# Earlier partial sums in product 1, one tile more of them, and the DMA transpose issued ahead of the ReLU

### What does this kernel compute?

```
# layer 1: y = ((1e-8 * ones) @ normalised((adj + adj.T) / 2)) @ x in form;
# the kernel forms it from sparse products with B = (adj != 0)
x = layernorm(x + L0(x, adj, adj))
x = layernorm(x + L1(x, adj, ...))                       # edge attention
# layer 3: 4 bit activations, 3 bit weights
s = relu(matmul(quant(x), quant(weight)) * scales)       # "support"
x = layernorm(x + matmul(adj / f, quant(s)) * f2)
x = layernorm(x + L3(x, adj, ...))                       # masked attention
```

### Which lines change?

Three things. In product 1, the first partial sum (tile 7) takes its first step right behind the first row block, and its second behind the second block, where tile 8 now begins too; the later fillers keep the number of steps per block, but each tile of them is one further, so that tile 12 gets a partial sum of 13 steps. For this the small matmul that turns r, and its copy out of bank 7, stand ahead of the first block. The third group of warm-up matmuls is 14 instead of 17. In product 2, `q_turned(m - 1)` stands ahead of `support(m - 2)` in ScalarE's queue.

Steps that are done before the stream ends, for tiles 7 to 12: 2, 4, 7, 10, 13, 0 before; 2, 2, 4, 7, 10, 13 after.

```diff
+SPLIT_WARM_UP = (40, 14, 14)
+
+RESIDENT = 7
+
+SPLIT_FILLERS = (((7, 0, 1, 0), (7, 1, 2, 1)),
+           ((8, 0, 2, 1),),
+           ((9, 0, 2, 2), (9, 2, 4, 3)),
+           ((10, 0, 2, 4), (10, 2, 5, 5), (10, 5, 7, 6)),
+           ((11, 0, 3, 7), (11, 3, 5, 8), (11, 5, 8, 9), (11, 8, 10, 10)),
+           ((12, 0, 3, 11), (12, 3, 5, 12), (12, 5, 8, 13), (12, 8, 13, 14)))
+
 WARM_UP = (40, 14, 17)
-
-RESIDENT = 7
-
 FILLERS = (((7, 0, 2, 1),),
            ((8, 0, 2, 2), (8, 2, 4, 3)),
            ((9, 0, 2, 4), (9, 2, 5, 5), (9, 5, 7, 6)),
...
-    part_sum = [...] + [qbuf]
+    part_sum = [...] + [qbuf, sbufs[0]]
...
                 if m == T - 1:
                     turned(2, 0)
+                if m and m - 1 < Q_BY_DMA:
+                    q_turned(m - 1)
                 if m >= 2:
                     support(m - 2)
-                if m and m - 1 < Q_BY_DMA:
-                    q_turned(m - 1)
...
             first_rows()
+            dve.wait_ge(S("r_psum"), 1)
+            dve.tensor_copy(r_turned, psum[0:T, HT - 1, 0:P]).then_inc(S("r_turned"), 1)
             v1_low(0)
             for k in range(1, T):
                 b_rows(k)
                 if k == 2:
-                    dve.wait_ge(S("r_psum"), 1)
-                    dve.tensor_copy(r_turned, psum[0:T, HT - 1, 0:P]).then_inc(S("r_turned"), 1)
+                    part_out(0)
                 v1_low(k)
...
-                for n, job in enumerate(FILLERS):
-                    if job[-1][3] == k - 1:
+                for n, job in enumerate(SPLIT_FILLERS):
+                    if n and job[-1][3] == k - 1:
                         part_out(n)
...
-            for count, (name, value) in zip(WARM_UP, (("ident_f", 1), ("first_half", 16), ("B_made", 1))):
+            for count, (name, value) in zip(SPLIT_WARM_UP, (("ident_f", 1), ("first_half", 16), ("B_made", 1))):
                 pe.wait_ge(S(name), value)
+                if name == "B_made":
+                    pe.wait_ge(S("r_made"), 1)
+                    pe.matmul(psum[0:T, HT - 1, 0:P], r, ident_f, start=True, stop=True).then_inc(S("r_psum"), 1)
                 for n in range(count):
                     pe.matmul(psum[:, 0, 0:2 * P], ident[:], mem.mean_matrix[:].bitcast(FP16), start=True, stop=True)
...
-                pe.wait_ge(S("r_made"), 1)
-                pe.matmul(psum[0:T, HT - 1, 0:P], r, ident_f, start=True, stop=True).then_inc(S("r_psum"), 1)
```

More of the change, by code:

```diff
@@ L223, in structured_split @@
     unread, fourth = (pair_b[:, 4 * b:4 * b + 4].rearrange("p k h d -> p (k h d)").bitcast(FP32) for b in range(2))
-    fillers = {job[0][0]: (n, job[-1][2]) for n, job in enumerate(FILLERS)}
+    fillers = {job[0][0]: (n, job[-1][2]) for n, job in enumerate(SPLIT_FILLERS)}
     qT = [pair_a[:, T - 2 + b, 0, :].rearrange("p (k c) -> p k c", c=P) for b in range(2)]
@@ L246, in structured_split @@
     qbuf, sbufs = carve(61440, [D], FP32), [carve(63488, [D], FP32)]
-    part_sum = [pair_b[:, 8 + n].rearrange("p h d -> p (h d)").bitcast(FP32) for n in range(T - K4 - 8)] + [qbuf]
+    part_sum = [pair_b[:, 8 + n].rearrange("p h d -> p (h d)").bitcast(FP32) for n in range(T - K4 - 8)] + [qbuf, sbufs[0]]
     r_row = carve(65536, [N], FP32)
@@ L392, in bank_free @@
         if s < 0:
-            return "part_sum", len(FILLERS)
+            return "part_sum", len(SPLIT_FILLERS)
         if s < SECOND + 3:
```

### Where does the old version spend its time?

One profiled execution on the slowest core, in us unless ns is written; L12 is line 12 of the kernel. 1 busy time (PEld: TensorE's weight loads), 2 busy tenths in 40 slices (PEclk: granted clock), 3 DMA queues, 4 the chain that ended last, 5 costly groups with the idle time before them and its releaser, 6 DMA issues.

```text
span 358.4 us, 5381 instructions; the slowest of 8 cores (355.9 to 358.4 us)
## 1 busy us (share of the span) xinstructions
PE 344.7 (96%) x1991; PEld 172.2 (48%) x1991; DVE 267.7 (75%) x557; ACT 160.0 (45%) x211; POOL 80.5 (22%) x147
## 2 busy tenths in 40 slices
PE   7889999999999999999999999999999999999893
PEld 5533444444444444434444444554545555765542
DVE  1577875459998757889998889987843787577884
ACT  3566655634115550556543434311453466533430
POOL 6242223220000002203311311125444612000101
PEclk9999999999999999999999999999999999999998
DMA  6999999999942585497666469428857720300001
GB/s 147 328 348 330 336 344 330 316 326 391 351 145 73 182 267 197 92 259 221 163 166 187 147 204 357 133 79 258 276 157 266 189 105 2 117 3 2 0 1 61
DMA packets 29055, 70.39 MB, mean 196 GB/s; under 512 B 10442, under 2 KB 11234, under 8 KB 26724
## 3 DMA queue, kind: packets, MB, share of 16 engines
q1 hardware_dynamic: 17140, 57.71, 49.4%
q10 hardware_dynamic: 10064, 6.03, 6.6%
q0 software_dynamic: 1824, 6.29, 5.9%
HBM read 50.87 MB, written 17.32 MB: 190 GB/s over the span
## 4 chain that ended last, share of the span: by engine, by line
PE 83%; DMA 7%; DVE 4%; POOL 2%; ACT 1%; SPq 1%; issue 1%; POOLq 0%; DVEq 0%; ACTq 0%
PE psum L1557 42%; PE psum L1538 11%; PE psum L1681 10%; DMA big<-in_adj 5%; PE psum L1591 4%; PE psum L1504 4%; DMA big<-arena 2%; PE psum L1741 2%; PE psum L1755 1%; PE psum L1793 1%; PE psum L1648 1%; DVE arena L1211 1%; PE psum L1934 1%; POOL small L602 1%; DVE small L1011 1%
## 5 line engine op out<-in xcount | busy, mean ns | idle before, releaser
L1557 PE MATMUL psum<-big 128*128 128x512 f16 x728 | 160.5, 379 | 0.0
L1557 PEld LDWEIGHTS psum<-big 128*128 128x128 f16 x728 | 70.8, 98 | 84.3 <-issue 0.2
L1538 PE MATMUL psum<-big 128*128 128x512 f16 x196 | 44.7, 379 | 1.6 <-DVE big L877 1.6
L559 POOL TENSOR_SCALAR small<-small 128x1 f32<-128x1 f32 x16 | 10.5, 657 | 104.4 <-DVE small L1012 104.3
L1538 PEld LDWEIGHTS psum<-big 128*128 128x128 f16 x196 | 18.5, 98 | 26.4 <-DVE big L877 5.2
L699 ACT ACTIVATE arena<-psum,small 128x512 f32<-128x512 f32 x15 | 10.3, 688 | 45.8 <-PE psum L1591 45.8
L1681 PE MATMUL psum<-big 128*128 128x512 f16 x128 | 29.4, 379 | 0.0
L877 DVE SCALAR_TENSOR_TENSOR big<-arena,small,big 128x512 f16<-128x512 f32 x16 | 12.0, 752 | 22.4 <-ACT big L648 22.4
L661 ACT ACTIVATE arena<-arena,small 128x2048 f32<-128x2048 f32 (+15 forms) x16 | 19.2, 1197 | 17.7 <-DVE arena L964 10.7
L654 ACT ACTIVATE big<-arena,small 128x512 f16<-128x512 f32 x16 | 11.4, 719 | 35.0 <-DVE arena L897 28.3
L648 ACT ACTIVATE big<-arena,small 128x512 f16<-128x512 f32 x16 | 11.5, 722 | 23.7 <-POOL small L541 23.7
(11 more groups left out here) (302 smaller groups left out, 509.2 us busy)
## 6 DMA issues: line engine op xcount, KB each, us to landing
arena<-in_adj SPq DMA_DIRECT2D x12, 1024.0 KB, 11.1
b_scratch<-big SPq DMA_DIRECT2D x16, 512.0 KB, 16.4
arena<-in_x SPq DMA_DIRECT2D x16, 256.0 KB, 11.5
big<-in_adj SPq DMA_DIRECT2D x4, 1024.0 KB, 11.5
x_scratch<-arena ACTq DMA_DIRECT2D x16, 256.0 KB, 4.3
v_scratch<-big SPq DMA_DIRECT2D x16, 256.0 KB
arena<-in_adj SPq DMA_DIRECT2D x3, 512.0 KB, 6.2
arena<-row_scratch SPq DMA_DIRECT2D x1, 1024.0 KB, 14.3
```

Source lines behind the costliest of these rows:

```text
L1538: last = pe.matmul(psum[:, j, :], B[:, k, j * P:(j + 1) * P], v1[:, k, h, :], start=(k == 0 and h == 0), stop=(k == T - 1 and h == 1), ski ...
L1557: last = pe.matmul(psum[:, bank(s), :], B[:, k, i * P:(i + 1) * P], v[:, k, h, :], start=(k == first and h == 0), stop=(k == T - 1 and h = ...
```

### What were the times without the change?

| | |
|---|---|
| time, median of 3 (lowest, highest) | 359.9 us (359.57, 360.37) |
| the profiled execution: time, span | 360.17 us, 358.4 us (cores 355.9 to 358.4) |
| PE busy (x1991) | 344.7 us, 96% |
| DVE busy (x557) | 267.7 us, 75% |
| ACT busy | 160.0 us, 45% |
| POOL busy | 80.5 us, 22% |
| chain that ended last | PE 83%, DMA 7%, DVE 4%, POOL 2% |
| granted TensorE clock of the cores | 0.997 to 0.999 |

### Did it help?

The edit cost 1.5% of the run time.

The changed kernel takes 365.6 us (median of 6, 365.35 to 367.16) against 359.7 us (median of 6, 359.29 to 360.64) of the kernel before: a ratio of 1.0153, 95% interval 1.0136 to 1.0171. It is 1.5% slower, and 2.0 us above the top of the predicted range. Executions in which the cores of a die ran longer at a lower granted clock are left out of every ratio here, and the trace of the last experiment, which has such a die, is read for times on the other die only.

The account below looks back on a forecast made before the run. TensorE was taken to bound the kernel, running without a pause from about 27 to 157 us. From 359.9 us, plus 3.3 for the later last v2 pair, minus 0.8 for the transpose, came 362.4; predicted 362.3 us, range 359.2 to 363.6.

Parts of the forecast that it names:

- The variance comes late and TensorE waits 1.0 us: Product 1: variance partial ready at 107.8 us, TensorE wants it at 106.8; product 1 ends 0.2 us later than before.
- Half a microsecond of slack for the last pair can't take a shift of 3.5 to 4.2 us: Last v2 pair shifts 3.45 to 4.15 us, to 138.0 to 138.7; TensorE passes there 3.0 to 3.7 us later.
- the sum: Whole kernel: 359.9 us, plus 3.3 for the later last v2 pair, minus 0.8 for the transpose wait, gives 362.4 us.
- the forecast of 362.4 us: Whole kernel: the time that 359.9 + 3.3 - 0.8 us gives; the stated prediction was 362.3 us.
- The transpose issued 1.5 us earlier removes a wait of 0.8 us: Product 2, ScalarE's reordered queue: transpose issued about 1.5 us earlier, when q16 is ready; should remove TensorE's 0.8 us wait.
- the minus 0.8: Product 2: the 0.8 us taken off the forecast time for TensorE's removed wait for a transpose.
- The other side: Idle pieces and loads absorb VectorE's shift, no new waits; gains 0.9 to 1.1 and 0.8 give 358.1 us; faster 0.17.
- The 0.9 us of matmuls: Behind the stream: two filler steps, four matmuls, move into early waits, so 0.86 us leaves that stretch.
- the 0.2 us more for a smaller early wait: Before the stream's end: a smaller early wait could raise the 0.86 us gain to at most 1.1 us.

Follow-up runs that it names:

- the last experiment: The changed kernel with ScalarE's two squaring passes of the third check moved behind the last v2 pair's high part; 363.3 us against 361.8 of the kernel before, ratio 1.0038.

### Why was the prediction wrong?

- **Main cause.** The change lengthens the work between the end of the stream and the end of tile 10 from 82 matmuls to 98. VectorE's chain starts from that tile, so it ran 2.7 us late at its start and 3.7 us late at its end on the slowest core (3.5 us at the start on the average of the eight). Its end is the last v2 pair, which the first tile of product 2 waits for. TensorE stood idle 3.5 us for that pair, and then, on five of eight cores, did its next 66 matmuls at a granted clock that had fallen, down to 0.50: 17.2 us instead of 14.4 on the slowest. With the same early steps given to tiles such that tile 10 again ended behind 82 matmuls, the ratio to the kernel before fell from 1.0153 to 1.0012.
- **"The variance comes late and TensorE waits 1.0 us": right.** 1.1 us. The trace of before held it: the variance was ready 5.0 us after VectorE started on tile 10.
- **"Half a microsecond of slack for the last pair can't take a shift of 3.5 to 4.2 us": right.** The pair was ready at 138.2 us (forecast 138.0 to 138.7), and TensorE passed there 3.3 us later than before (forecast 3.0 to 3.7; 3.9 us on the average of the eight cores). With ScalarE's two squaring passes moved behind the pair, the wait fell from 3.5 to 1.4 us and the ratio from 1.0153 to 1.0038.
- **The step that failed: the sum took TensorE's pace behind the wait as before.** It priced the idle time and not what the idle time does to the clock. With matmuls that nothing reads put into the wait, the pair came no earlier, but the clock stayed at full on all eight cores and the 66 matmuls took 14.4 us on each. The missing term measured 2.8 us on the slowest core, 2.6 us on the slowest of the profile with the old queue order, and 1.3 to 1.7 us on the other eight cores that fell in the two; 362.4 + 2.8 = 365.2 us, against 365.6 measured. That this sum closes so well is partly luck. With the extra matmuls in the wait the ratio to the kernel before was still 1.0123 (1.0094 to 1.0152), 364.2 us at 359.7, so the forecast of 362.4 us didn't come with a full clock either: the wait for a transpose, which the sum took off with 0.8 us, was back on four cores (0.6 to 1.0 us). Without that gain the sum is 363.2 us, at the lower end of that interval (363.1 to 365.2 us). What the fall costs the whole program stays open between two estimates, each with some 0.7 us of noise or more: putting matmuls into the wait took 1.1 us off (1.0153 to 1.0123) and brought 0.8 back for the transpose, which makes 1.9 us; moving the squaring passes took 4.1 us off (1.0153 to 1.0038), of which 2.1 are the shorter wait, and brought the same 0.8 back, which makes 2.8 us.
- **"The transpose issued 1.5 us earlier removes a wait of 0.8 us": the second step that failed.** With the queue order alone the ratio was 0.999 (0.9974 to 1.0007), and TensorE still waited 0.8 us on the same core. The transpose was issued 1.5 us earlier against TensorE's work, as forecast, but its issue took 2.7 us instead of 1.3, and it landed as late as before. The prediction took the landing to follow the issue. The DMA engines' share in that stretch was 99% before, and I take it that this is why; no run tried it by itself. In the changed kernel the wait vanished all the same, and with the old queue order as well. So the minus 0.8 was in the result by luck. Where the extra matmuls kept the clock up, the wait was back on four cores, so the slowed matmuls probably hid it, but this isn't shown: of the six cores whose clock held without them, in two profiles, only one waited, 0.5 us.
- **The other side, "the gains add up to 358.1 us": it didn't come even where both long waits were away.** The 0.9 us of matmuls had left the stretch behind the stream; of the 0.2 us more for a smaller early wait nothing is seen, as the stream ended at 80.8 us on the average of the eight cores in both kernels. But with the early steps given to tiles such that tile 10 ended as before, TensorE arrived earlier at the last v2 pair and waited 0.4 to 1.5 us there. VectorE's chain, with 0.7 us more in it for the added partial sum of tile 12, sets that point, and the gain ends in front of it.

### What carries over to other kernels?

Before work of the busiest engine is moved to fill its gaps, look at which tile another engine's chain starts from, and keep the work up to that tile no longer; equal totals in another order are not equal. Where a sum leaves an idle time of some 3 us on TensorE, add a term for slow matmuls behind it (here up to 2.8 us on a core), and widen the range upwards. Before an earlier issue of a DMA is counted as a gain, look at how busy the DMA engines are there: at 99% it gained nothing in this case. And compare the average of the cores too, not the slowest core alone: its earlier end of the stream looked like a gain and was scatter.

### What did the runs show of the hardware?

- Behind a wait of TensorE of 2.7 to 3.6 us the granted clock fell on ten of sixteen cores in two profiles (to 0.50 over a stretch of 3.3 us on the slowest core of each); on the other six, with waits of 2.5 to 3.6 us, it held. Behind waits of 0.4 to 1.5 us it held on all eight cores in the profile with the tiles in another order. Which cores fell differed between the profiles, and the 66 matmuls behind the wait lost 1.3 to 2.8 us where it did.
- The issue of a DMA transpose of 128x512 fp16 occupied ScalarE's queue for 1.2 to 1.5 us on the eight cores of the kernel before. Issued 1.5 us earlier against TensorE's work, behind two loads of a check that had been issued 1.6 and 2.0 us before it, it took 2.6 to 2.9 us on three cores and 1.5 to 1.7 us on five, and the ReLU behind it in the queue had to wait for it. TensorE waited 0.6 to 1.0 us for the transpose on just those three cores, and 0.2 us at most on the others. In the profiles with the tiles in another order and with the matmuls in the wait it was the same: the issue took 2.0 to 2.7 us on the eight cores that waited (0.4 to 1.0 us), and at most 1.5 us on the other eight.
